# Rounding the MLP weights on VectorE instead of ScalarE, with new group sizes and a new order of work, in a fused attention and quantised MLP block

## The edit

`scale_weights` moves from ScalarE's list of steps to VectorE's, with the same waits and semaphores; each `activation(Copy, scale)` becomes a `tensor_scalar` multiplication:

```diff
@@ block.scalar
-            def scale_weights():
-                wait_load(act, "mlp")
-                nc.scalar.activation(mp_8[:, :], mp_sb[:, :], ACT.Copy, scale=W_SCALE).then_inc(quant8, 1)
-                act.wait_ge(row_in, 16)
-                nc.scalar.activation(fb2_8[:, :], row_sb[:, 2:2 + D], ACT.Copy, scale=W_SCALE).then_inc(quant8, 1)
-                act.wait_ge(quant8, 1)
-                nc.scalar.activation(w1_q[:, :], mp_8[:, 0:C * P], ACT.Copy, scale=1.0 / W_SCALE).then_inc(w1_up, 1)
@@ block.vector
+            def scale_weights():
+                wait_load(dve, "mlp")
+                nc.vector.tensor_scalar(mp_8[:, :], mp_sb[:, :], W_SCALE, None, ALU.mult).then_inc(quant8, 1)
+                dve.wait_ge(row_in, 16)
+                nc.vector.tensor_scalar(fb2_8[:, :], row_sb[:, 2:2 + D], W_SCALE, None, ALU.mult).then_inc(quant8, 1)
+                dve.wait_ge(quant8, 1)
+                nc.vector.tensor_scalar(w1_q[:, :], mp_8[:, 0:C * P], 1.0 / W_SCALE, None, ALU.mult).then_inc(w1_up, 1)
```

The groups and the shares of the engines:

```diff
-TILES = [3, 4, 4, 4, 4, 4, 4, 3, 2]
+TILES = [3, 3, 4, 4, 4, 4, 4, 3, 3]
 XN_ON_POOL = [1, 2, 3, 2, 4, 3, 2, 3, 2]
-XN_ON_ACT = [2, 2, 1, 2, 0, 0, 0, 0, 0]
-XQ_ON_POOL = [1, 3, 4, 4, 4, 4, 4, 3, 1]
-RELU_ON_ACT = [4, 4, 3, 3, 2, 3, 3, 3, 3]
+XN_ON_ACT = [1, 1, 1, 2, 0, 0, 0, 0, 0]
+XQ_ON_POOL = [2, 3, 4, 4, 4, 3, 4, 3, 1]
+RELU_ON_ACT = [4, 4, 3, 3, 2, 3, 3, 3, 2]
-FILLERS = [8, 38, 19, 5]
+FILLERS = [9, 31, 2, 2]
```

The whole table `DUE` is new, and with it the order on every engine. The lines that matter most here (before, after):

```diff
-    stats1=[375, 485, 715, 977, 1110, 1325, 1569, 2218, 3232],
+    stats1=[380, 574, 745, 1091, 1245, 1658, 1993, 2315, 3032],
-    spread_gates=[405],
+    spread_gates=[930],
-    scale_weights=[845],
+    scale_weights=[887],
-    row_maxima=[1244, 1470, 1921, 2513, 2868, 3151, 3630, 4255, 4573],
+    row_maxima=[1030, 1377, 1798, 2234, 2578, 3273, 3519, 4155, 4581],
-    stats2=[1815, 2325, 2734, 3319, 3711, 4111, 4614, 5031, 5541],
+    stats2=[1551, 2125, 2668, 3139, 3609, 3953, 4437, 4926, 5358],
```

More of the change, by code:

```diff
@@ new lines @@
+    stats1=[380, 574, 745, 1091, 1245, 1658, 1993, 2315, 3032],
+    fold_mm1=[386],
+    fold_cp1=[486],
+    rstd1=[500, 694, 890, 1252, 1459, 2168, 2643, 2961, 3229],
+    fold_mm2=[594],
+    normalise_pool=[595, 790, 1123, 1373, 1580, 2514, 2764, 3628, 3767],
+    transpose_x=[651, 1021, 1429, 1779, 2234, 2641, 3143, 3769, 4122],
+    scale_means=[683, 880, 1225, 1540],
+    fold_cp2=[691],
+    normalise_act=[704, 915, 1339, 1580],
+    normalise_dve=[719, 0, 0, 0, 0, 2424, 2802, 0, 3928],
@@ new lines @@
+    negate_mask=[742],
+    copy_ident=[757],
+    project_keys=[789, 867, 1134, 1600, 1914, 2382, 2862, 3473, 3942],
+    copy_xT=[808, 1075, 1530, 1843, 2312, 2725, 3267, 3832, 4310],
+    copy_keys=[871, 954, 1236, 1702, 2155, 2516, 2965, 3554, 4025],
+    scale_weights=[887],
+    spread_gates=[930],
+    scores=[948, 1295, 1685, 2079, 2468, 3014, 3389, 4059, 4369],
+    gate=[998],
+    widen_weights=[1002],
+    row_maxima=[1030, 1377, 1798, 2234, 2578, 3273, 3519, 4155, 4581],
+    exponentials=[1112, 1416, 1891, 2362, 2812, 3318, 3871, 4194, 4627],
@@ new lines @@
+    transpose_probs=[1215, 1557, 2019, 2595, 3097, 3536, 4005, 4457, 4810],
+    fold_base=[1262],
+    copy_probsT=[1293, 1756, 2095, 2665, 3208, 3601, 4076, 4528, 4940],
+    attend=[1362, 1825, 2280, 2774, 3298, 3681, 4157, 4617, 5071],
+    copy_base=[1378],
+    reciprocals=[1438, 1790, 2450, 2659, 3024, 3600, 4244, 4570, 5033],
+    residual=[1460, 1915, 2472, 2920, 3414, 3822, 4266, 4713, 5183],
+    stats2=[1551, 2125, 2668, 3139, 3609, 3953, 4437, 4926, 5358],
+    rstd2=[1752, 2279, 2850, 3325, 3853, 4099, 4583, 5046, 5478],
@@ new lines @@
+    quantise_pool=[1858, 2375, 3057, 3446, 4220, 4402, 4704, 5152, 5583],
+    quantise_dve=[1882, 0, 0, 0, 0, 4218, 0, 0, 5568],
+    split_base=[1944],
+    transpose_xq=[1999, 2551, 3274, 3917, 4432, 4846, 5138, 5395, 5681],
+    copy_xqT=[2042, 2772, 3469, 4135, 4577, 4889, 5202, 5494, 5758],
+    hidden=[2165, 2943, 3580, 4243, 4682, 4980, 5273, 5574, 5818],
+    relu0=[2217, 3066, 3715, 4349, 4743, 5024, 5316, 5612, 5856],
+    relu1=[2263, 3113, 3658, 4468, 4802, 5083, 5375, 5661, 5905],
@@ L109 @@
+    relu2=[2570, 3020, 3772, 4409, 0, 5142, 5435, 5710],
+    relu3=[2616, 3159],
+    mlp_out=[2687, 3187, 3802, 4490, 4868, 5160, 5412, 5706, 5905],
+    result=[2861, 3357, 4088, 4644, 5044, 5294, 5622, 5833, 6050],
+    relu_dve3=[0, 0, 3749, 4372, 4861, 5110, 5467, 5689, 5942],
+    relu_dve2=[0, 0, 0, 0, 4793, 0, 0, 0, 5889],
+    keep_warm0=[385.5],
+    keep_warm1=[593.5],
+    keep_warm2=[650.5],
+    keep_warm3=[866.5],
 )
-FILLERS = [8, 38, 19, 5]
+FILLERS = [9, 31, 2, 2]
 class Share(list):
@@ L626, in relu @@
                 return stage
[L628 removed]
+            schedule(once=dict(copy_ident=copy_ident, gate=gate, negate_mask=negate_mask,
                                copy_base=copy_base),
```

48 lines of the change are left out of this document (1 added, 47 removed).

## The computation

```python
def _proj(x, W1, b1, W2, b2):
    h = einsum('bsd,od->bso', x, W1) + b1
    return einsum('bsd,od->bso', h, W2) + b2
q = _proj(layernorm(x)); k = _proj(context)          # same W1, b1, W2, b2
attn = softmax(q @ k.T / sqrt(128) + mask)           # mask (1, 128, 120)
x = x + tanh(g_xattn) * (attn @ context)

def fixed_quant(x, width, frac):                     # 8 bits; ACT (8, 4), weights (8, 6)
    return clip(round(x * 2**frac), -128, 127) / 2**frac
def quantized_linear(x, w, b):
    return einsum('bsi,oi->bso', fixed_quant(x, 8, 4), fixed_quant(w, 8, 6)) + fixed_quant(b, 8, 6)
h = relu(fixed_quant(quantized_linear(layernorm(x), w1, b1), 8, 4))     # hidden width 512
x = x + tanh(g_ffn) * quantized_linear(h, w2, b2)
```

## Where the time went without the edit

| | us |
|---|---|
| median of 3 runs (lowest, highest) | 66.65 (66.58, 66.75) |
| the profiled execution | 66.68 |
| its span | 64.9 |
| busy in the span: TensorE | 57.8 (89%) |
| VectorE | 54.7 (84%) |
| ScalarE | 52.4 (81%) |
| GpSimd | 44.5 (69%) |
| DMA read and written | 6.88 MB and 2.10 MB |

### One profiled run, no edit

How to read it: one execution, slowest core, us unless ns; L and a number is a source line. 1 busy time by engine, 2 the same in 40 slices (tenths; PEclk the granted TensorE clock), 3 DMA queues, 4 the chain that set the end, 5 groups by cost and what they waited for, 6 DMA issues and landing times.

```text
span 64.9 us, 1898 instructions
## 1 busy us (share of the span) xinstructions
PE 57.8 (89%) x565; PEld 45.9 (71%) x565; DVE 54.7 (84%) x308; ACT 52.4 (81%) x145; POOL 44.5 (69%) x92
## 2 busy tenths in 40 slices
PE   4999799768999899999999999999999899996830
PEld 4988574517877788795979899699696779464510
DVE  4569959496999899999799999999999998888620
ACT  2600889849999979999999999999999969769600
POOL 5958888994790894698999999906997949133000
PEclk9999999999999999999999999999999999999999
DMA  0899999999980000000000003120300403041232
GB/s 0 231 412 405 416 414 406 414 400 408 406 324 23 0 0 5 10 0 0 10 0 0 0 5 119 58 111 0 128 34 0 169 8 144 18 162 73 93 121 81
DMA packets 3324, 9.09 MB, mean 140 GB/s; under 512 B 369, under 2 KB 754, under 8 KB 3314
## 3 DMA queue, kind: packets, MB, share of 16 engines
q1 hardware_dynamic: 3312, 8.98, 35.9%
q10 hardware_dynamic: 2, 0.00, 0.0%
HBM read 6.88 MB, written 2.10 MB: 138 GB/s over the span
## 4 chain that ended last, share of the span: by engine, by line
POOL 38%; issue 14%; DMA 14%; ACT 10%; DVE 9%; PE 4%; SPq 4%; POOLq 1%; ACTq 1%; DVEq 0%
POOL xq L377 17%; DMA load_sb<-in_packed 14%; POOL rs L359 12%; ACT pr L597 4%; POOL xn L367 4%; SPq L326 4%; DVE st L641 3%; POOL rs L355 2%; ACT prT L606 2%; PE bank_A L483 2%; DVE load_sb L707 2%; PE bank_O L524 2%; ACT xn L573 1%; DVE mv L644 1%; ACTq L149 1%
## 5 line engine op out<-in xcount | busy, mean ns | idle before, releaser
L624 ACT ACTIVATE h<-bank_H,fb_q 128x512 int8<-128x512 f32 (+2 forms) x28 | 16.2, 645 | 2.2 <-PE bank_H L509 2.1
L641 DVE BATCH_NORM_STATS2 st<-load_sb 128x6 f32<-128x128 f32 x64 | 14.0, 279 | 2.4 <-DMA load_sb<-in_packed 2.3
L359 POOL TENSOR_TENSOR rs<-ve,half 128x4 f32<-128x4 f32 (+2 forms) x9 | 8.5, 941 | 9.3 <-DVE nm L648 9.3
L597 ACT ACTIVATE pr<-sc,mn 128x120 f32<-128x120 f32 x32 | 12.4, 408 | 0.9 <-DVE mn L695 0.9
L377 POOL TENSOR_SCALAR xq<-load_sb,nm,rs 128x128 int8<-128x128 f32 x28 | 12.3, 456 | 0.8 <-POOL rs L359 0.2
L355 POOL TENSOR_TENSOR rs<-ve,half 128x4 f32<-128x4 f32 (+2 forms) x9 | 8.5, 942 | 2.6 <-DVE nm L648 2.6
L367 POOL TENSOR_SCALAR xn<-load_sb,nm,rs 128x128 f32<-128x128 f32 x22 | 9.6, 448 | 0.5
L467 PEld LDWEIGHTS bank_S<-kpT,xaT 128*128 128x128 f32 x64 | 8.1, 191 | 2.6 <-issue 2.3
L483 PE MATMUL bank_A<-load_sb,prT 120*128 120x128 f32 x64 | 9.1, 283 | 0.3 <-ACT prT L606 0.3
L707 DVE SCALAR_TENSOR_TENSOR load_sb<-bank_A,rec,load_sb 128x128 f32<-128x128 f32 x32 | 9.1, 343 | 0.4 <-DVE rec L700 0.3
L524 PE MATMUL bank_O<-w_q,h 128*128 128x128 bf16 x128 | 9.2, 219 | 0.2
(11 more groups left out here) (80 smaller groups left out, 102.0 us busy)
## 6 DMA issues: line engine op xcount, KB each, us to landing
load_sb<-in_packed SPq DMA_DIRECT2D x6, 496.0 KB, 8.0
out_y<-y_sb SPq DMA_DIRECT2D x6, 256.0 KB, 2.0
load_sb<-in_packed SPq DMA_DIRECT2D x2, 512.0 KB, 11.0
load_sb<-in_packed SPq DMA_DIRECT2D x1, 576.0 KB, 14.2
load_sb<-in_packed SPq DMA_DIRECT2D x1, 514.0 KB, 6.1
load_sb<-in_packed SPq DMA_DIRECT2D x1, 448.0 KB, 5.3
load_sb<-in_packed SPq DMA_DIRECT2D x1, 432.0 KB, 12.7
load_sb<-in_packed SPq DMA_DIRECT2D x1, 428.0 KB, 13.3
```

Source lines behind the costliest of these rows:

```text
L359: nc.gpsimd.tensor_tensor(rs2[:, of(g, n=1)], ve2[:, of(g, n=1)], half[:, of(g, n=1)], ALU.pow).then_inc(rs2_done, 1)
L597: nc.scalar.activation(pr[i][:, j, :], sc[i][:, j, :], ACT.Exp, scale=-1.0, bias=mn[:, of(g, j, 1)], accum_out=den[:, of(g, j, 1)]).then_i ...
L624: nc.scalar.activation(low_byte(h16[g % RING], hcols(c, g)), bank_H[c][:, cols(g)], ACT.Relu, bias=fb1_q[:, c:c + 1]).then_inc(h_act[c], 1)
L641: nc.vector.bn_stats(st[:, START[g] + j, :], x_of(g, j)).then_inc(st_done, 1)
```

## A guess before measuring

No one engine bounds it: VectorE, ScalarE and TensorE are all full between 15.10 and 54.90 us. The terms 1.34 + 0.10 - 0.51 = 0.93 us less gave 65.7; range 64.8 to 66.7.

## Timing with the edit

The edit saved 1.4% of the run time.

The changed kernel takes 65.69 us (median of 4 runs, 65.63 to 65.95) against 66.69 for the kernel before beside it (66.58 to 66.75): ratio 0.986, 95% interval 0.983 to 0.989. The forecast was 65.7. Its profiled execution took 65.66 with a span of 63.9, before 66.68 and 64.9. Times of runs are medians with disturbed executions left out; where executions fall into two groups, both are told.

The account below looks back on a forecast made before the run.

Parts of the forecast that it names:

- The conversions: Weight conversions moved from ScalarE to VectorE, behind scale_means(1): they cost VectorE 1.95 us and free 1.68 on ScalarE.
- row_maxima(0): VectorE's first maxima, moved ahead of stats1(3) and stats1(4): start at 11.0 us instead of 13.91, 2.9 earlier.
- VectorE sets it: In the front, scores(0) ends at 10.8 us, so VectorE's own work fixes the start of row_maxima(0) at 11.0.
- rival B: Front gain lasts longer: conversions take about 1.15 us, or VectorE's small waits almost vanish; 0.8 more, 64.9; chance 0.16.
- The waits: VectorE's three front waits, 0.80, 0.82 and 0.50 us, go; with overlap 0.88, 0.90 and 0.58.
- The lead at the relus of group 4: VectorE finishes relus 2 and 3 of group 4 (51.94 us before) 1.34 earlier.
- the ledger: VectorE's gains and costs up to the relus of group 4: 2.70 - 2.47 + 0.91 = 1.14 us earlier.
- rival C: Conversions and GpSimd's instructions exclude one another: 0.6 us on VectorE, 66.3, or 66.5 with conversions at 2.15; chance 0.10.
- The tail: Behind hidden(8), the last group's third tile costs about 0.5 us: relus, matmuls, result and output.
- The beat: Fixed pace of late groups, ScalarE's relus waiting for TensorE's hidden matmuls: kept, with 0.1 us gained at hidden(8).
- D: Lead is lost in the full stretch and only the longer end remains: slower, 67.05 us at none left; chance 0.11.
- E: Weights land late, VectorE stands until about 9.6 us with row_maxima(0) behind it: 0.9, giving 66.6; chance 0.05.

Follow-up runs that it names:

- e6: Changed kernel with TensorE's gate spread early, right behind fold_mm1: 65.33 and 65.40 us in two executions, 66.28 to 67.69 in the other four.
- e9: Changed kernel with the gate spread early and the base's fold behind scores(1): 65.09, 65.11 and 65.38 us in three executions, 66.39 to 66.74 in five.
- e5: Changed kernel with the 128x1028 conversion made twice on VectorE, the first copy unused: 65.82 us, ratio 0.988.
- e8: Changed kernel with the gate spread early and 19 of the 44 keep-warm matmuls gone: 66.20 us, ratio 0.993.
- e4: Changed kernel with the tile groups of the kernel before (3, 4, five of 4, 3, 2): 67.31 us, ratio 1.009.
- e1: Changed kernel with the weight conversions back on ScalarE, at the same place in the plan: 66.95 us, ratio 1.004.
- e2: Kernel before with only the weight conversions moved to VectorE, behind scale_means(2): 66.96 us, ratio 1.003.
- e7: Changed kernel with stats2 of group 8 one place later, behind relu 3 of group 6: 66.54 us, ratio 0.999.
- e3: Kernel before with row_maxima(0) ahead of stats1(4) and the mask's negation early: 66.75 us, ratio 1.001.

## Afterwards

### Why the prediction was right, by its own steps

The time was 65.69 for 65.7, and that close only by luck. The forecast added up 1.34 + 0.10 - 0.51 = 0.93; measured are a lead of 1.90 at the relus of group 4, 0.33 lost from there to hidden(8) and 0.57 behind it, 1.00. The lead was 0.56 more than forecast, the way to hidden(8) cost 0.43 more.

**The conversions** were the mis-sized term: 1.95 forecast, 8.88 to about 10.0 measured, 1.15. The 1028-wide one took 0.68, (0.68 - 0.16) / 1024 = 0.5 ns an element, half of what the 0.28 of the earlier trace rows had suggested. The rule that I set aside, of the Trainium skill (VectorE: DVE Perf Modes, section "Mode 2×_2P — use both read ports for one tensor"), gave about 1.2 and the trace agrees. The row of 0.28 was of another form: that instruction multiplies and then adds a value that it reads for each partition, where the conversions multiply by a constant. The 1x128 conversion itself took 0.21, which fits the low rate (0.16 + 124 x 0.5 ns = 0.22). Whether the form makes the difference, no run tests. The weights didn't land near 8.25 either, but at 8.70; VectorE came to them at 8.88 and so did not wait.

**row_maxima(0)** came at 10.87 for 11.0, yet not because VectorE was busy until then, as forecast: it was free at about 10.0 and waited 0.84 for scores(0), which ended where the forecast had it (9.78 + 0.93 for 9.9 + 0.9). The step "VectorE sets it" failed; TensorE sets it. So rival B's cheap conversions were real, but their 0.8 went into this wait: 64.9 would have needed scores(0) earlier as well, and e6's and e9's best executions (65.33, 65.09) are the nearest to it.

**The waits** went as said: those at 9.85, 12.57 and 15.10 are gone, and the negation at 12.74 took 0.16. The first exponential came at 11.46 for 11.8.

**The lead at the relus of group 4** was 1.90 for 1.34. By the sums of VectorE's rows, from 3.76 to that point: idle 3.65 of 48.18 before, 2.00 of 46.28 after, so 1.65 less idle and 0.25 less busy. Ahead of 15.10 the idle fell by 1.18 (three waits of 2.12 gone, 0.84 new), behind it by 0.47, where the forecast had taken 0.2. Busy time should have grown by about 1.0 by the ledger, of which the conversions explain 0.8; another part is in the short operations of the variances and means, 6.3 us before and 5.8 after, of which 0.34 had been credited; some 0.25 stay open. That the small waits would shrink a little, and not altogether, was right. That VectorE gains least was not: TensorE's scores(0) and scores(1) start 1.22 and 1.33 earlier (9.78 for 11.00, 13.41 for 14.74), VectorE's row_maxima(1) 2.05, ScalarE's first exponential 2.76.

**The port** (rival C): GpSimd's power beside the conversions took 1.45 instead of 1.01. Rows of GpSimd:

```profile
8.97 1.45 POOL L355 TENSOR_TENSOR rs<-ve,half 128x4 f32<-128x4 f32 x1 [0.17 <-DVE nm L639]
...
12.99 1.01 POOL L355 TENSOR_TENSOR rs<-ve,half 128x4 f32<-128x4 f32 x1 [0.31 <-DVE nm L639]
```

and e5's 1.46 repeats it; in the other runs it took 1.01 (e8) to 1.52 (e4) beside a wide conversion, and 1.01 in e1 and e2, where none ran beside it. The bf16 conversion on VectorE was not held, it took 0.41, less than the 0.66 that I had put down for it. So something of the kind is there, though the rows don't show that the two exclude one another; its price fell on GpSimd, which has room, and not on VectorE, where it was put at 0.6.

**The tail** cost 0.57 behind hidden(8) for the 0.51 forecast: the last result ends 2.91 behind its start (60.95 + 0.62 - 58.66), before 2.48 (62.23 + 0.48 - 60.23), so 0.43 up to there for 0.41, and the rest is the output.

**The beat** is the other mis-sized term: it was to be kept, with 0.10 gained at hidden(8). Hidden(5), (6), (7) and (8) start 1.80, 1.71, 1.52 and 1.57 earlier than before (52.30, 55.09 and 57.87 there). So the last step gained 0.05 for the 0.10, but the three ahead of it lost 0.38. Half of that, 0.19, is between hidden(6) and hidden(7), 2.97 where e7 has 2.77, because relu 3 of group 6 now stands behind stats2(8). That is the price of the early stats2(8), which the forecast put at nothing; e7 shows that the old place would cost 0.76 with three tiles in group 8.

**D** (the lead lost in the full stretch) did not happen: row_maxima(2) to the relus of group 4 took 29.85 after (18.79 to 48.64) and 29.52 before (21.02 to 50.54). The stretch is rigid and hands on nearly all that it is given. But it also shows what D would take: e1 and e4 lose the gain with one late step ahead of it. **E** came true in single executions (e5, e6).

Open: whether row_maxima(1) ahead of stats1(5) is what e3 lacked, how e4's 1.5 us part between groups and order, and how much of the gain is the late load of the kernel before (last section).

### What to carry to other kernels

Where several engines are full in the middle, ask of each edit in front only when the fullest engine gets its first critical input, and whether it has a gap from there on; a step is free where the engine waits and dear where critical work stands behind it, and the share of busy time doesn't tell which (ahead of 15.10 VectorE was the busier one, 8.92 us against 6.82, and yet the place for the conversions). Price an operation by a row of its own form and width. And when an order is replanned, test its last groups by themselves, as one operation one place later took back the gain of the whole front.
